# Softmax scaling in two attention stages: from the probabilities to the output of the value products

## What was changed

GpSimd no longer scales the probabilities. It inverts a unit's four row sums, spreads each over 32 columns into a 128x128 tile, TensorE turns that tile into the second half of the PSUM tile that the value products use, ScalarE copies it to SBUF, and VectorE multiplies the value products' output by it. In self-attention the scaled output goes to an SBUF tile, from which ScalarE makes the rounded upper part and VectorE, one step later, the remainder; in cross-attention it goes straight to the output tile. The turns of the probabilities now wait for the exponentials alone.

```diff
@@ -113,16 +114,22 @@
     A.inverse = sb(f"{tag}_inverse", [P, RING, H4], F32)
     A.S = ps(f"{tag}_S", [P, H4, SEQ], F32)
     A.T = ps(f"{tag}_T", [P, 2, QB, P], F32)
-    A.O = [ps(f"{tag}_O{r}", [P, SEQ], F32) for r in range(out_banks)]
+    A.spread = sb(f"{tag}_spread", [P, RING, H4, 32], F32)
+    A.inverse_t = sb(f"{tag}_inverse_t", [P, RING, P], F32)
+    A.normed_out = sb(f"{tag}_normed_out", [P, RING, P], F32) if split_out else None
+    A.ON = [ps(f"{tag}_ON{r}", [P, 2, P], F32) for r in range(out_banks)]
...
     def turn(g, u, pair):
         qb = u % QB
-        pe.wait_ge(A.probs_ready, g * 2 * UNITS + 2 * u + pair + 1)
+        pe.wait_ge(A.exp_done, g * H4 * UNITS + H4 * u + 2 * pair + 2)
         for j in (2 * pair, 2 * pair + 1):
...
         values_ready(g, u)
-        since(pe, A.out_hi, g, UNITS, u - len(A.O) + 1)
-        if A.split_out:
-            since(pe, A.out_lo, g, UNITS, u - len(A.O) + 1)
+        pe.wait_ge(A.inverse_lifted, g * UNITS + u + 1)
         for kc in range(qb + 1):
             for j in range(H4):
                 at = 32 * j
-                last = pe.matmul(A.O[u % len(A.O)][at:at + 32, 0:P],
+                last = pe.matmul(A.ON[u % len(A.ON)][at:at + 32, 0, :],
                                  v[:, b * QB + kc, at:at + 32], A.probs_t[:, u % RING, j, kc, :],
                                  start=(kc == 0), stop=(kc == qb), skip_group_check=True)
         last.then_inc(A.pv_done, 1)
+
+    def turn_inverse(g, u):
+
+        since(pe, A.normed, g, UNITS, u - len(A.ON) + 1)
+        pe.wait_ge(A.spread_ready, g * UNITS + u + 1)
+        pe.transpose(A.ON[u % len(A.ON)][:, 1, :], A.spread[:, u % RING].rearrange("p h n -> p (h n)"),
+                     C.ident[:, :]).then_inc(A.inverse_turned, 1)
...
         for pair in range(2):
             if not ended:
                 scores(s, pair)
+            if pair == 0 and (at := behind(g, s, PV_LAG)):
+                turn_inverse(*at)
             beside(2 * s + pair)
...
         since(act, A.turned, g, H4 * UNITS, H4 * (s - RING) + 2 * pair + 2)
+        since(act, A.inverse_ready, g, UNITS, s - RING + 1)
...
     for s in range(PV_LAG if ended else UNITS):
+        if at := behind(g, s, PV_LAG):
+            go, u = at
+            since(act, A.normed, go, UNITS, u - RING + 1)
+            act.wait_ge(A.inverse_turned, go * UNITS + u + 1)
+            act.copy(A.inverse_t[:, u % RING, :], A.ON[u % len(A.ON)][:, 1, :]).then_inc(A.inverse_lifted, 1)
         if not ended:
             exps(s, 0)
         beside(2 * s)
         if not ended:
             exps(s, 1)
-        if at := behind(g, s, PV_LAG):
+        if A.split_out and (at := behind(g, s, PV_LAG)):
             (go, u), ro = at, r if s >= PV_LAG else 1 - r
-            act.wait_ge(A.pv_done, go * UNITS + u + 1)
+            act.wait_ge(A.normed, go * UNITS + u + 1)
             if u == 0:
                 out_free(go, ro)
-            act.copy(out_hi[ro][:, u * P:(u + 1) * P], A.O[u % len(A.O)][:, 0:P]).then_inc(A.out_hi, 1)
+            act.copy(out_hi[ro][:, u * P:(u + 1) * P], A.normed_out[:, u % RING, :]).then_inc(A.out_hi, 1)
         beside(2 * s + 1)
         if not (ended and s >= T_LAG) and (at := behind(g, s, T_LAG)):
             lift(act.copy, A, *at, H4 - 1, act)
...
-    def inverses(s, pair):
-        heads = slice(2 * pair, 2 * pair + 2)
-        dve.wait_ge(A.exp_done, g * H4 * UNITS + H4 * s + 2 * pair + 2)
-        dve.reciprocal(A.inverse[:, s % RING, heads], A.sums[:, s % RING, heads]).then_inc(A.inverse_ready, 1)
-
-    for s in range(PV_LAG if ended else UNITS):
+    def norm(s):
+
+        if at := behind(g, s, PV_LAG):
+            (go, u), ro = at, r if s >= PV_LAG else 1 - r
+            dve.wait_ge(A.pv_done, go * UNITS + u + 1)
+            if A.split_out:
+                since(dve, A.out_hi, go, UNITS, u - RING + 1)
+                since(dve, A.out_lo, go, UNITS, u - RING + 1)
+                to = A.normed_out[:, u % RING, :]
+            else:
+                if u == 0:
+                    out_free(go, ro)
+                to = out[ro][:, u * P:(u + 1) * P]
+            dve.wait_ge(A.inverse_lifted, go * UNITS + u + 1)
+            dve.tensor_tensor(to, A.ON[u % len(A.ON)][:, 0, :], A.inverse_t[:, u % RING, :],
+                              ALU.mult).then_inc(A.normed, 1)
+
+    def lower(s):
+
+        if A.split_out and (at := behind(g, s, LO_LAG)):
+            (go, u), ro = at, r if s >= LO_LAG else 1 - r
+            dve.wait_ge(A.out_hi, go * UNITS + u + 1)
+            if u == 0:
+                out_free(go, ro)
+            where = slice(u * P, (u + 1) * P)
+            dve.tensor_tensor(out_lo[ro][:, where], A.normed_out[:, u % RING, :], out_hi[ro][:, where].bitcast(F32),
+                              ALU.subtract).then_inc(A.out_lo, 1)
+
+    for s in range(LO_LAG if ended else UNITS):
         late = None if ended and s >= T_LAG else behind(g, s, T_LAG)
         for pair in range(2):
             if not ended:
                 extrema(s, pair)
+            if pair == 0:
+                lower(s)
             if late:
                 for j in ((0, 1), (2,))[pair]:
                     lift(dve.tensor_copy, A, *late, j, dve)
-            if pair == 1 and A.split_out and (at := behind(g, s, PV_LAG)):
-                (go, u), ro = at, r if s >= PV_LAG else 1 - r
-                dve.wait_ge(A.out_hi, go * UNITS + u + 1)
-                if u == 0:
-                    out_free(go, ro)
-                where = slice(u * P, (u + 1) * P)
-                dve.tensor_tensor(out_lo[ro][:, where], A.O[u % len(A.O)][:, 0:P], out_hi[ro][:, where].bitcast(F32),
-                                  ALU.subtract).then_inc(A.out_lo, 1)
-            if not ended:
-                inverses(s, pair)
+            if pair == 1 and not (ended and s >= PV_LAG):
+                norm(s)
             beside(2 * s + pair)
-def attention_norm(pool, A, g, u):
-
-    n = (u % QB + 1) * P
-    for j in range(H4):
-        if j % 2 == 0:
-            pool.wait_ge(A.inverse_ready, g * 2 * UNITS + 2 * u + j // 2 + 1)
-        p = A.probs[:, u % RING, j, 0:n]
-        last = pool.tensor_tensor(p, p, A.inverse[:, u % RING, j:j + 1].broadcast_to((P, n)), ALU.mult)
-        if j % 2:
-            last.then_inc(A.probs_ready, 1)
+def attention_spread(pool, A, C, g, u):
+
+
+    pool.wait_ge(A.exp_done, g * H4 * UNITS + H4 * u + H4)
+    pool.tensor_tensor(A.inverse[:, u % RING, :], A.sums[:, u % RING, :], C.minus_one[:, :],
+                       ALU.pow).then_inc(A.inverse_ready, 1)
+    since(pool, A.inverse_turned, g, UNITS, u - RING + 1)
+    pool.wait_ge(A.inverse_ready, g * UNITS + u + 1)
+    each = A.inverse[:, u % RING, :].unsqueeze(2).broadcast_to((P, H4, 32))
+    pool.tensor_tensor(A.spread[:, u % RING, :, :], each, C.one[:, :, :], ALU.mult).then_inc(A.spread_ready, 1)
...
-                    sp.wait_ge(A.out_hi, UNITS * (g + 1))
+                    sp.wait_ge(A.normed, UNITS * (g + 1))
...
```

More of the change, by code:

```diff
@@ L40 @@
 PV_LAG = 2
+LO_LAG = 3
 RING = 2
@@ L120, in attention_buffers @@
     A.inverse_ready = sem(f"{tag}_inverse_ready")
-    A.probs_ready = sem(f"{tag}_probs_ready")
+    A.spread_ready = sem(f"{tag}_spread_ready")
+    A.inverse_turned = sem(f"{tag}_inverse_turned")
+    A.inverse_lifted = sem(f"{tag}_inverse_lifted")
     A.turned = sem(f"{tag}_turned")
@@ L125, in attention_buffers @@
     A.pv_done = sem(f"{tag}_pv_done")
+    A.normed = sem(f"{tag}_normed")
     A.out_hi = sem(f"{tag}_out_hi")
@@ L267, in attention_scalar, with attention_vector @@
             lift(act.copy, A, *at, H4 - 1, act)
-def attention_vector(dve, A, C, g, r, scale, out_hi, out_lo, out_free, ended=False, beside=nothing):
+def attention_vector(dve, A, C, g, r, scale, out, out_hi, out_lo, out_free, ended=False, beside=nothing):
     def extrema(s, pair):
@@ L325, in constants @@
     C.eps = sb("eps", [P, 4], F32)
+    C.one = sb("ones_of_heads", [P, H4, 32], F32)
+    C.minus_one = sb("minus_one_of_heads", [P, H4], F32)
     made = sem("constants_made")
@@ L334, in _ @@
             pool.memset(C.eps[:, :], EPS).then_inc(made, 1)
-            pool.wait_ge(made, 4)
+            pool.memset(C.one[:, :, :], 1.0).then_inc(made, 1)
+            pool.memset(C.minus_one[:, :], -1.0).then_inc(made, 1)
+            pool.wait_ge(made, 6)
             pool.affine_select(out=C.ident[:, :], in_=C.ident[:, :], compare_op=ALU.not_equal, fill=1.0, base=0,
@@ L341, in _ @@
                                pattern=[[-1, P]], channel_multiplier=1).then_inc(made, 1)
-            pool.wait_ge(made, 6)
+            pool.wait_ge(made, 8)
     return C
@@ L451, in group @@
                     for u in range(UNITS):
-                        attention_norm(pool, A, g, u)
+                        attention_spread(pool, A, C, g, u)
                         for n in range(3):
@@ L607, in group @@
                 def group(g, r):
```

(12 more changed lines are left out.)

## The program it belongs to

```python
scores = jnp.einsum('bhqd,bhkd->bhqk', q, k) / math.sqrt(hd)
scores = jnp.where(causal, scores, -jnp.inf)
att = jax.nn.softmax(scores, axis=-1)
out = jnp.einsum('bhqk,bhkd->bqhd', att, v)
```

## The kernel as it stood

| | before |
|---|---|
| time, median of 3 runs | 1839.03 us (1837.67 to 1840.03) |
| profiled execution | 1835.37 us, span 1833.6 us |
| TensorE (PE) busy | 1535.2 us, 84% |
| VectorE (DVE) busy | 1047.1 us, 57% |
| ScalarE (ACT) busy | 632.3 us, 34% |
| GpSimd (POOL) busy | 458.2 us, 25% |

### One profiled run, no edit

The page is one execution under the profiler, slowest core; times in us unless marked ns, Lnnn a source line. Parts: engine busy times, 40 slices in busy tenths (PEclk is TensorE's granted clock), DMA queues, the critical chain, the costliest instruction groups (busy, mean ns, idle before and its releaser), DMA issues. The chain is left out here.

```text
span 1833.6 us, 26063 instructions
## 1 busy us (share of the span) xinstructions
PE 1535.2 (84%) x8898; PEld 1158.6 (63%) x8898; DVE 1047.1 (57%) x2288; ACT 632.3 (34%) x1520; POOL 458.2 (25%) x559
## 2 busy tenths in 40 slices
PE   5899989999984899639896797844999999999980
PEld 4677767777762677525553565633777777777760
DVE  2354544555464366426664857564666666666647
ACT  3344444444352111125553655533222222222210
POOL 1343443445342244215551001101000000000007
PEclk9999999999985899756766888976999999999995
DMA  4101101110003755241206211006122222222014
GB/s 161 35 1 58 59 15 47 59 59 1 24 24 106 220 154 166 86 126 43 74 13 244 54 24 46 23 23 230 58 69 69 69 69 70 69 71 70 30 34 162
DMA packets 75480, 138.19 MB, mean 75 GB/s; under 512 B 8790, under 2 KB 47720, under 8 KB 74600
## 3 DMA queue, kind: packets, MB, share of 16 engines
q1 hardware_dynamic: 74792, 132.55, 21.6%
q0 software_dynamic: 576, 4.19, 1.1%
HBM read 98.97 MB, written 33.55 MB: 72 GB/s over the span
## 5 line engine op out<-in xcount | busy, mean ns | idle before, releaser
L314 POOL TENSOR_TENSOR sa_probs<-sa_probs,sa_inverse 128x128 f32<-128x128 f32 (+3 forms) x256 | 178.9, 723 | 278.3 <-DVE sa_inverse L284 278.3
L249 ACT ACTIVATE sa_probs<-sa_S,sa_shift 128x128 f32<-128x128 f32 (+3 forms) x256 | 132.7, 523 | 195.7 <-DVE sa_shift L277 190.8
L475 PE MATMUL sa_projected<-xh,wh 128*128 128x512 f32 x384 | 162.7, 424 | 35.3 <-DVE xl L583 12.1
L236 DVE COPY sa_probs_t<-sa_T 128x128 f32<-128x128 f32 (+2 forms) x192 | 88.3, 486 | 181.9 <-PE sa_T L196 181.7
L1970 POOL TENSOR_TENSOR ffn_sum<-ffn_acc,s_down 128x1024 f32<-128x1024 f32 x8 | 21.4, 2706 | 530.7 <-DMA s_down<-in_s_down 529.3
L475 PE MATMUL sa_projected<-xh,wl 128*128 128x512 f32 x384 | 153.1, 399 | 0.0
L475 PE MATMUL sa_projected<-xl,wh 128*128 128x512 f32 x384 | 152.8, 398 | 0.0
L1821 ACT ACTIVATE ffn_gate<-G,ffn_scales 128x512 f32<-128x512 f32 x44 | 30.3, 689 | 340.3 <-PE U L1739 340.3
L277 DVE CUSTOM_DVE_ANT_0 sa_S<-sa_S,causal 128x128 f32<-128x128 f32 (+3 forms) x256 | 121.0, 514 | 45.6 <-PE sa_S L179 40.6
L1755 PE MATMUL Y<-ffn_hi,ffn_hh 128*128 128x512 f32 x352 | 141.5, 402 | 3.8 <-DVE ffn_acc L1885 3.8
L1739 PE MATMUL G<-x2h,ffn_hi 128*128 128x512 f32 x352 | 141.7, 403 | 3.0 <-DVE ffn_lo L1849 3.0
(11 more groups left out here) (236 smaller groups left out, 3317.3 us busy)
## 6 DMA issues: line engine op xcount, KB each, us to landing
ffn_raw<-in_ffn SPq DMA_DIRECT2D x66, 512.0 KB, 3.6
wraw<-in_wqkv SPq DMA_DIRECT2D x24, 512.5 KB, 4.7
scratch_o_hi<-oh SPq DMA_DIRECT2D x8, 512.0 KB, 2.6
scratch_o_lo<-ol SPq DMA_DIRECT2D x8, 512.0 KB, 3.0
woraw<-in_wo SPq DMA_DIRECT2D x8, 512.0 KB, 5.3
oh_t<-scratch_o_hi SPq DMA_DIRECT2D x8, 512.0 KB, 4.6
ol_t<-scratch_o_lo SPq DMA_DIRECT2D x8, 512.0 KB, 5.9
x_t<-in_x SPq DMA_DIRECT2D x8, 512.0 KB, 6.3
```

The costliest lines, as they stand in the source:

```text
L236: eng_copy(A.probs_t[:, u % RING, j, 0:n, :], A.T[:, j % 2, 0:n, :]).then_inc(A.lifted_s if lifted_by_scalar(j) else A.lifted_v, 1)
L249: act.activation(A.probs[:, s % RING, j, 0:n], A.S[:, j, 0:n], ACT.Exp, bias=A.shift[:, s % RING, j:j + 1], scale=-1.0, accum_out=A.sums[: ...
L314: last = pool.tensor_tensor(p, p, A.inverse[:, u % RING, j:j + 1].broadcast_to((P, n)), ALU.mult)
L475: last = pe.matmul(bank[:, :], w[:, m, c, :], x[:, c, at], start=(k == 0), stop=(k == len(terms) - 1), skip_group_check=True)
```

## Timing with the edit

New time over old: 0.9969, so close to no change.

| | before | after |
|---|---|---|
| time, median of 18 runs each | 1839.62 us (1832.46 to 1844.96) | 1834.39 us (1827.45 to 1841.22) |
| ratio to before | | 0.9969, 95% interval 0.9956 to 0.9981 |
| profiled execution | 1835.37 us, span 1833.6 us | 1836.05 us, span 1834.3 us |
| self-attention, first scores to last store | 59.1 to 567.2: 508.1 us | 60.8 to 596.9: 536.1 us |
| cross-attention, first scores to last store | 811.7 to 976.6: 164.9 us | 839.7 to 979.0: 139.3 us |

The account below looks back on a forecast made before the run. The prediction took TensorE to bound self-attention, and the chain through VectorE and a half-slow TensorE to bound cross-attention. Self-attention's middle +8, cross-attention -17 and self-attention's last group -4 made -13 us, so 1826 us, range 1805 to 1844.

Parts of the forecast that it names:

- self-attention was put at +4 us with its last group: Self-attention as a whole: its middle would lose about 8 us and its last group gain 4 us.
- New stalls for the projection bank: Self-attention: ScalarE empties the bank later, stalling 0.5 to 1 us in two half steps of each of seven groups, +9 us.
- 64 more turns on a full TensorE: Self-attention: TensorE gains 64 turns of inverses at 0.147 us each, +9 us.
- -10 us from waits taken away: Self-attention: TensorE's 3.8 us of waits for scaled probabilities and part of 12.6 us of projection waits for VectorE go.
- The last group of self-attention: Self-attention's last group, 8 units without filler, should gain a quarter of cross-attention's gain, -4 us.
- Cross-attention, put at -17 us: Whole cross-attention stage: VectorE's relief, -22 us, and TensorE's lost waits, partly taken back by added turns; -17 us.
- VectorE's chain: Cross-attention: VectorE loses 10.5 us of reciprocals and their 20.8 us of waiting, gains 9 us of products: -22 us.
- The 7 us for the added turns: Cross-attention: TensorE gains 32 turns at 0.23 us each, +7 us, unless denser work lifts the clock.
- GpSimd's product was cheap for self-attention: Self-attention: GpSimd's 25% of busy time costs little; TensorE waits for scaled probabilities only 3.8 us of 420.

## Review

### Why the prediction was wrong

The direction was right, the size was not: 13 us were forecast and 5.2 measured, ratio 0.9969 (0.9956 to 0.9981). The main cause of the outcome is that self-attention became 28 us longer in the profile, which used up a gain of 26 us in cross-attention. It became longer because VectorE's product (the output times the inverses) was put behind a lift, a copy of turned probabilities from PSUM to SBUF, that needs TensorE's turn after the projection; and everything on ScalarE behind the copy of that product's result came late with it. With the product moved ahead of the lift, and nothing else changed, self-attention took 506.9 us instead of 536.1 (508.1 before the change) and the kernel 1804.95 us, ratio 0.9812 (0.9781 to 0.9843). That the sign was right is in part luck: self-attention was put at +4 us with its last group and lost 28, and only a gain in cross-attention beyond the forecast, 25.6 us in place of 17, made up for some of that.

- **New stalls for the projection bank, put at +9 us: this is the step that failed, by its size.** The bank is the one piece of PSUM through which the next group's projections go. The mechanism was named: ScalarE makes the upper part of the output only after the product, and empties the bank behind it. The price of one such stall was right too, 0.5 to 1 us: by the median of three groups the half steps that follow such an emptying, 2, 12 and 14, grew by 0.99, 0.84 and 0.51 us. (A group has eight steps, each with two half steps, one for each pair of heads.) But two half steps a group were counted. Those that grew by more than 0.1 us are six (0, 2, 8, 12, 14, 15), and over the seven groups with projections they lost 11.8 + 5.9 + 1.5 + 7.7 + 3.7 + 4.4 = 35.0 us. The late copy delays not only the emptying of the bank but also ScalarE's own lift and, through the projection's parts ql and kl, VectorE. And two things stood in no term: with one output tile TensorE itself waited for the product before it turned the next inverse, 4.6 us in all, and some 4.7 us came through the clock, which fell after stalls. With the copy of the upper part moved to the end of ScalarE's step, half steps 2, 12, 14 and 15 recovered and the kernel took 1811.01 us; half step 0 recovered in part when the product came earlier.
- **64 more turns on a full TensorE, put at +9 us by the mean busy time of a turn, 0.147 us.** Half steps 4 and 6, which have a new turn and no new wait, grew by 0.07 us, and 64 x 0.07 is 4.5 us. That is half the price, and it may still be too much: half steps 5 and 7, just behind them, got shorter by nearly as much. In half steps 0, 2, 8, 12 and 14 this price is part of the sums above.
- **-10 us from waits taken away.** Half step 3 lost 3.1 us over the seven groups, where the copy of the values no longer stands behind a reciprocal (TensorE's matmuls waited 6.4 us for that copy before and 1.5 after); all half steps that got shorter sum to 4.3 us.
- **The last group of self-attention, put at -4 us:** from its first scores to the last store, 51.3 us before and 47.9 after. It was held up as well: with the copy of the upper part at the end of its step it took 42.1 us.
- **Cross-attention, put at -17 us:** 25.6 us, and 28.2 us with the change made there alone (1804.24 us, ratio 0.9818, 0.9789 to 0.9847). VectorE's chain was the right place to look: with the reciprocals put back beside that change the stage lost 15.5 of the 28.2 us. The 7 us for the added turns do not show in the stage: the granted clock rose from 0.68 to 0.89, and a turn of the probabilities cost 309 ns on the mean instead of 378. Whether the clock is a cause or a result of the shorter stage stays open, and so does what makes up the other 12.7 us.

That GpSimd's product was cheap for self-attention, and that TensorE bounds it there, held: taking 132 us of work from GpSimd over both stages won nothing on balance in the part of this one that projections fill. With the product moved ahead of the lift its seven groups still took 7 us more than before, and only the last group, without projections, got shorter, by 8.5 us.

The hold-up on ScalarE is a queue that goes strictly in order. In the trace the copy of the upper part waited 1.99 us for the product and started at 397.43 us, and only behind it, at 397.63 us, the emptying of a bank that had been ready since about 396.7 us (an estimate: before the change the emptying began 0.20 us after the next turn did, which here is 396.73). The Trainium skill says so too, on the page "PSUM — Partial Sum Buffer", section "Engine vs sequencer instructions": ScalarE's, VectorE's and GpSimd's queues are "strict FIFO". The trace agrees, by the 0.9 us between 396.73 and 397.63.

### What to carry to other kernels

When a change makes an instruction wait for something later, list what stands behind that instruction on its engine, step by step, and price each of them: here the copy of the upper part was needed by nobody soon, and moving it behind what it held up gave back 23 of the 28 us. A result that is ready early should be used early on an engine that goes in order: the product's inputs were there half a step before the lift's, and swapping the two was worth 29 us in that stage. Measure two stages that share a change apart; a total of -0.3% hid -26 and +28 us. And ask of each stage whether it needs the change at all: with the product moved ahead of the lift the kernel took 1804.95 us, and with the change in cross-attention alone 1804.24.

### What the runs showed of the hardware

TensorE's granted clock fell from 2.4 to 1.2 GHz inside a stretch that was over 90% busy on the whole: after 4 us in which TensorE was busy for 2.42 us, matmuls of 128x512 took 0.63 us instead of 0.39 for some 3 us, with the mean granted clock of the next 5 us at 0.66. One wait of TensorE there, of 0.97 us, did not always do it: two groups later it waited 0.97 us at the same place of its program, and the matmuls behind it stayed at 0.39 us.

In cross-attention, where TensorE's turns waited 6.0 us for GpSimd and 4.1 for VectorE before, the mean granted clock of the stage rose from 0.68 to 0.93 with the change made there alone.

GpSimd's inversion, a power of -1 on a 128x4 tile, took 1007 ns a piece where VectorE's reciprocal of a 128x2 tile took 164. It comes two steps ahead of its use and delayed little: from 126 to 563 us TensorE's weight loads waited 1.0 us in all for the tile that is made from it.

VectorE's subtraction that makes the remainder, with both inputs in SBUF, took 0.286 us at the median; where it started within 0.3 us behind GpSimd's 2.4 us subtraction of 128x1024 elements, once in most groups with the copy moved or the product moved, it took 2.29 to 2.49 us and ended about when GpSimd did. Before the change, with one input in PSUM, it took 0.294 us at most, but never ran beside that subtraction, so the place of the input is not shown to be the reason.
